# Two attention layers on eight cores: another order of work in the first layer's opening stage

## The chip, the cores and the metric

The kernel runs on the 8 cores of one Trainium2 chip, two dies of four cores each. Every core works on one image of the batch and shares nothing with the others. A time is the device time of one execution in microseconds (us), set by the slowest core. The median of three runs of the kernel before is 536.88 us (534.83 to 612.65).

## The reference

Two residual attention blocks follow each other on x of shape (8, 512, 32, 32), all in float32. Cut to one image, with 512 channels, 1024 positions, 8 heads of 64 and 32 groups of 16 channels:

```python
for layer in range(2):
    g = x.reshape(32, 16 * 1024)                       # GroupNorm over 16 channels x 1024 positions
    h = (g - g.mean(1)) * rsqrt(g.var(1) + 1e-5)
    h = h.reshape(512, 1024) * gamma[:, None] + beta[:, None]
    q, k, v = split(w_qkv @ h + b_qkv)                 # 3 x 512 x 1024, 8 heads of 64
    a = softmax(q.T @ k / 8)                           # per head, 1024 x 1024
    x = x + w_o @ (a @ v) + b_o
```

The second layer has another order of the rows of w_qkv, which the host lays out beforehand. "Layer 1" in the title of the change is the first of the two, index 0 in the program.

## The kernel before

**Tiles.** The 512 channels lie as four tiles (kt = 0 to 3) of 128 partitions by 1024 columns, each in two halves (n = 0, 1) of 512 columns. The residual x lives in `x_res`. A float32 product of TensorE is either made of raw float32 operands, which is two records of the profile for one product, or of three products of operands split in a high part (rounded, fp32r) and a low part (the difference): `w_hi`/`w_lo` and `h_hi`/`h_lo`, in `three()` at L983.

**The opening stage of layer 0** is what the change touches; everything behind it keeps its order. It has these steps for each channel tile:

- VectorE takes the statistics of each half (`half_stats`, L772) and joins them (`joined_stats`, L777 and L778).
- TensorE averages the means over the 16 channels of a group with a product of one column (`group_mean`, L1086), VectorE forms the spread (`gn_mean`, L784 to L787), TensorE averages that (`group_var`, L1093), and VectorE adds epsilon (`gn_var`, L793).
- GpSimd raises it to the power -1/2 (`rstd_of`, L531). VectorE makes `gain` and `shift` from it (`gn_gain`, L801 and L804).
- The normalized tile is written whole, in float32, to `probs[kt]`: half 0 by VectorE (`h_whole`, L810), half 1 by ScalarE (L602). ScalarE writes the high parts `h_hi` (L599). The low parts `h_lo` are whole less high: tiles 0 and 1 by GpSimd (L537), tiles 2 and 3 by VectorE (L817).
- TensorE accumulates the first head pair's k and q for both halves (`SUMMED[0]`, four items a tile) from the whole tile and the raw weights of chunk `QK0` (L1014). These are 4 tiles x 4 items = 16 products, 32 records.

Then TensorE goes through `mixed(0)`: eight v items of twelve products each (L983), with the maxima products of head 0 (L1052) between them. v needs the split weights of `WV0` and `WV1` and the low parts of h. ScalarE makes `w_hi` (L589); GpSimd makes `w_lo` (L525).

**What sets the order.** Each engine's list is written out by hand. On TensorE `GROUPS_AT` names the averages that are put ahead of item i of half n of tile kt, as (kt, n, i), and `WARM` the numbers of products of zeros (L1123) that fill TensorE before the first real ones. `POOL_START` is GpSimd's list. VectorE's and ScalarE's are in their `start()` functions. All waits are on counting semaphores, and every engine runs its list strictly in order. The first loads are issued by the SP queue (first half of x's tile 0, tile 1, the parameters, `QK0`, tiles 2 and 3, `WV0`, `WV1`) and one by ScalarE's queue (second half of tile 0).

Of the kernel before, what the change touches and what calls it, by code (L numbers as in the profile page):

```python
# [15 lines left out]
F32 = mybir.dt.float32  # L16
# [10 lines left out]
KT = C // P  # L27
# [26 lines left out]
WARM = {"first": 15, "mean": 2, "var": 3, "next": 1}  # L54
# [81 lines left out]
def head_slots():  # L136
# [31 lines left out]
GROUPS_AT = [{(0, 0, 1): [("var", 1)], (0, 1, 1): [("mean", 2)], (1, 0, 1): [("var", 2)], (1, 1, 1): [("mean", 3)], (2, 0, 1): [("var", 3)]},  # L168
# [7 lines left out]
    [("rstd", 0, 0), ("rstd", 1, 0), ("low", 0, 0), ("low", 0, 1), ("rstd", 2, 0), ("low", 1, 0), ("low", 1, 1), ("rstd", 3, 0), ("w", WV0, 0), ("w", WV0, 1), ("w", WV1, 0), ("w", WV1, 1)],  # L176
# [3 lines left out]
DVE_LOWS = [[(kt, n) for kt in range(KT) for n in range(HALVES) if (kt, n) not in lows] for lows in POOL_LOWS]  # L180
# [80 lines left out]
def splits_upto(chunk, n=HALVES - 1):  # L261

    return HALVES * (chunk - 1) + n + 1
# [14 lines left out]
def build(nc, x, weights, params, y):  # L278
# [8 lines left out]
    with ctx:  # L287
# [47 lines left out]
        beside_loaded = sem("beside_loaded")  # L335
        par_loaded = sem("par_loaded")
# [21 lines left out]
        h_whole_dve = sem("h_whole_dve")  # L358
# [22 lines left out]
        w_split = sem("w_split")  # L381
        h_lo_pool = sem("h_lo_pool")
# [41 lines left out]
        def h_whole_ready(layer, kt, n):  # L424

            if layer == 0:
                return (h_whole_act if n else h_whole_dve), kt + 1
            return h_whole_act, KT + HALVES * kt + n + 1
# [13 lines left out]
        def _(sp):  # L442
            def load_chunk(chunk):

                if chunk != BESIDE and STAGED.index(chunk) >= STAGES:
                    before = STAGED[STAGED.index(chunk) - STAGES]
                    if before == QK0:
                        sp.wait_ge(filled_act, upto("filled_act", 0, ("q", 0, HALVES - 1)))
                    else:
                        sp.wait_ge(w_split, splits_upto(before))  # L450
                sp.dma_start(landing(chunk)[:, :], weights[chunk // CHUNKS, chunk % CHUNKS]).then_inc(landed(chunk)[0], 16)
# [17 lines left out]
            sp.dma_start(par[:, :, :], params).then_inc(par_loaded, 16)  # L469
            load_chunk(QK0)  # L470
# [25 lines left out]
        def _(pool):  # L496
# [23 lines left out]
            def w_low(chunk, halves=range(HALVES)):  # L520

                slot = chunk % SLOTS
                for n in halves:
                    pool.wait_ge(w_hi_made, splits_upto(chunk, n))
                    gp.tensor_tensor(w_lo[:, slot, half_of(n)], landing(chunk)[:, half_of(n)],  # L525
                                     w_hi[:, slot, half_of(n)].bitcast(F32), ALU.subtract).then_inc(w_split, 1)
# [6 lines left out]
            def h_low(layer, kt, n):  # L533

                pool.wait_ge(h_hi_made, HALVES * (layer * KT + kt) + n + 1)
# [43 lines left out]
        def _(act):  # L579
# [24 lines left out]
            def normalize_h(layer, kt):  # L604

                act.wait_ge(shifts_made, layer * KT + kt + 1)
                if layer == 0:
                    h_whole(kt, HALVES - 1)
                    for n in range(HALVES):
                        h_high(kt, n)  # L610
                    return
# [47 lines left out]
            def start(layer):  # L659
                for kt in range(KT):  # L660
                    normalize_h(layer, kt)
                    if layer == 0 and kt in (1, 2):
                        whole_w_high(WV0 if kt == 1 else WV1)
                if layer == 0:
                    act.wait_ge(par_loaded, 16)
                places = SUMMED_BANK | dict(mixed(layer))
# [36 lines left out]
            act.dma_start(x_res[:, 0, half_of(1)], x[0:P, half_of(1)]).then_inc(x_half_loaded, 16)  # L703
            for layer in range(LAYERS):
# [28 lines left out]
        def _(dve):  # L733
# [73 lines left out]
            def h_whole(kt):  # L807

                dve.wait_ge(shifts_made, kt + 1)
                v.tensor_scalar(probs[kt][:, half_of(0)], x_res[:, kt, half_of(0)], gain[:, kt:kt + 1], shift[:, kt:kt + 1],  # L810
                                ALU.mult, ALU.add).then_inc(h_whole_dve, 1)

            def h_low(layer, kt, n):

                dve.wait_ge(h_hi_made, HALVES * (layer * KT + kt) + n + 1)
# [11 lines left out]
            def start(layer):  # L827
                if layer == 0:
# [37 lines left out]
                for kt, n in DVE_LOWS[layer]:  # L866
                    h_low(layer, kt, n)
# [100 lines left out]
        def _(pe):  # L968
# [17 lines left out]
            def split(layer, chunk, n=HALVES - 1):  # L986

                pe.wait_ge(w_split, splits_upto(layer * CHUNKS + chunk, n))
# [114 lines left out]
            def summed_item(layer, kt, item, first):  # L1103
# [8 lines left out]
                if kind == "k" and layer == 0:  # L1112
                    pe.wait_ge(*landed(QK0))
# [11 lines left out]
            def start(layer):  # L1125
                if layer == 0:
# [8 lines left out]
                    group_mean(layer, 1)  # L1135
                    warm(WARM["next"])
# [152 lines left out]
```

## Time and profile before

| | |
|---|---|
| runs | 534.83, 536.88, 612.65 us (median 536.88) |
| profiled execution | 534.33 us |
| its span, slowest core (core 6) | 532.6 us |
| spans of the 8 cores | 530.7 to 532.6 us |
| TensorE | 525.3 us busy, 99% of the span |
| VectorE, ScalarE, GpSimd | 368.5 (69%), 300.7 (56%), 257.9 (48%) us |

The span runs from a core's first instruction to its last, and the profiled execution's own time is 1.7 us more. PE is TensorE's matrix products, PEld its weight loads, DVE VectorE, ACT ScalarE, POOL GpSimd. In the rows of a timeline the first number is the start in us from the span's beginning, the second how long it lasted; an idle time before it and what ended it stand in brackets at the end. TensorE's products overlap in their records, so a step from start to start tells more than a duration.

### The profile page before, as it was taken

To read this page: it belongs to the slowest core of one execution; us is meant where nothing else is said; L and a number is where in the kernel's file an instruction comes from. 1 tells how busy PE (TensorE), PEld (TensorE's weight loads), DVE (VectorE), ACT (ScalarE), POOL (GpSimd) and SP (SyncE) were. 2 spreads that over 40 slices of the span, in tenths; PEclk is the share of its full clock that TensorE was granted. 3 is DMA by queue.
4 is the path that set the end of the run, shared out by engine and by line. 5 is a ranking of instruction groups with operands and counts; after the bars stand their busy time and mean duration, and the time that the engine had idled before them with its cause. 6 is when DMAs were issued, how large, how long until landed. Compare 5 with 4: busy or idle time off the path is not lost.

```text
span 532.6 us, 6566 instructions; the slowest of 8 cores (530.7 to 532.6 us)
## 1 busy us (share of the span) xinstructions
PE 525.3 (99%) x2325; PEld 328.6 (62%) x2325; DVE 368.5 (69%) x566; ACT 300.7 (56%) x519; POOL 257.9 (48%) x144
## 2 busy tenths in 40 slices
PE   7999999999999999999999999999999999999997
PEld 5478566656665665545788865665665566555465
DVE  5767727776787678858773963687668767884873
ACT  2754658447854775472167555854695469546410
POOL 3810481955297539480061019185809790947000
PEclk9999999999999999999999999999999999999999
DMA  8130010100010100031010001020001000000004
GB/s 238 41 80 1 2 39 16 45 5 16 21 41 9 52 21 0 13 87 41 0 41 0 1 0 41 0 62 0 22 2 58 0 22 6 15 0 21 0 1 158
DMA packets 8960, 16.18 MB, mean 30 GB/s; under 512 B 2144, under 2 KB 5216, under 8 KB 8928
## 3 DMA queue, kind: packets, MB, share of 16 engines
q1 hardware_dynamic: 8784, 15.50, 10.1%
q8 instruction: 19, 0.31, 0.2%
q10 hardware_dynamic: 144, 0.26, 0.1%
q14 instruction: 13, 0.11, 0.1%
HBM read 10.51 MB, written 2.10 MB: 24 GB/s over the span
## 4 chain that ended last, share of the span: by engine, by line
PE 97%; DMA 1%; DVE 1%; issue 0%; POOL 0%; SPq 0%; POOLq 0%
PE bank L983 31%; PE bank L1170 22%; PE bank L1155 13%; PE bank L1052 12%; PE bank L1160 11%; PE bank L1014 3%; PE bank L1058 2%; PE bank L1070 1%; DMA x_res<-x 1%; PE bank L1078 0%; PE bank L1064 0%; DVE stats L772 0%; PE bank L1093 0%; DVE x_res L824 0%; PE bank L1086 0%
## 5 line engine op out<-in xcount | busy, mean ns | idle before, releaser
L756 DVE TENSOR_REDUCE mx<-bank 128x1 f32<-128x512 f32 x256 | 163.8, 683 | 60.5 <-PE bank L1052 56.9
L692 ACT ACTIVATE probs<-bank 128x512 f32<-128x512 f32 x256 | 143.4, 598 | 88.2 <-PE bank L1160 81.9
L565 POOL TENSOR_TENSOR sum_pool<-sum_pool,probs 128x1024 f32<-128x1024 f32 x68 | 162.7, 2393 | 7.3 <-ACT probs L692 2.5
L1170 PE MATMUL bank<-probs,v_sb 128*64 128x512 f32 x512 | 124.4, 605 | 0.0
L565 POOL TENSOR_TENSOR sum_pool<-sum_dve,probs 128x1024 f32<-128x1024 f32 x14 | 33.2, 2371 | 176.2 <-ACT probs L692 163.2
L1155 PE MATMUL bank<-q_hh,k_lh 128*128 128x512 f32 x256 | 107.2, 419 | 0.0
L1160 PE MATMUL bank<-q_lm,k_h 65*128 65x512 f32 x256 | 101.6, 397 | 0.0
L1052 PE MATMUL bank<-k_lh,q_hh 128*128 128x512 f32 x256 | 82.0, 405 | 0.0
L1155 PEld LDWEIGHTS bank<-q_hh,k_lh 128*128 128x128 f32 x256 | 48.3, 189 | 40.7 <-issue 18.7
L1170 PEld LDWEIGHTS bank<-probs,v_sb 128*64 128x64 f32 x512 | 30.9, 136 | 57.7 <-issue 30.2
L1052 PEld LDWEIGHTS bank<-k_lh,q_hh 128*128 128x128 f32 x256 | 46.8, 190 | 22.5 <-DVE mx L756 11.5
L983 PE MATMUL bank<-h_hi,w_hi 128*128 128x512 f32 x144 | 56.6, 393 | 0.0
L983 PE MATMUL bank<-h_hi,w_lo 128*128 128x512 f32 x144 | 56.3, 391 | 0.0
L983 PE MATMUL bank<-h_lo,w_hi 128*128 128x512 f32 x144 | 56.1, 390 | 0.0
L1160 PEld LDWEIGHTS bank<-q_lm,k_h 65*128 65x128 f32 x256 | 48.5, 189 | 8.9 <-issue 0.6
L525 POOL TENSOR_TENSOR w_lo<-w_stage,w_hi 128x512 fp32r<-128x512 f32 x28 | 38.0, 1377 | 31.3 <-ACT w_hi L589 31.3
L748 DVE SCALAR_TENSOR_TENSOR q_lm<-bank,par,q_hh 64x512 fp32r<-64x512 f32 x32 | 23.9, 748 | 27.8 <-ACT q_hh L623 27.4
L651 ACT ACTIVATE q_lm<-bank 1x512 fp32r<-1x512 f32 x32 | 18.7, 586 | 28.7 <-PE bank L1058 28.4
L884 DVE TENSOR_TENSOR sum_dve<-probs 128x1024 f32<-128x1024 f32 x16 | 19.9, 1245 | 19.1 <-ACT probs L692 19.1
L983 PEld LDWEIGHTS bank<-h_lo,w_hi 128*128 128x128 f32 x144 | 27.0, 188 | 5.9
L983 PEld LDWEIGHTS bank<-h_hi,w_hi 128*128 128x128 f32 x144 | 27.1, 188 | 5.8
L983 PEld LDWEIGHTS bank<-h_hi,w_lo 128*128 128x128 f32 x144 | 27.1, 188 | 5.7
(79 smaller groups left out, 592.9 us busy)
## 6 DMA issues: line engine op xcount, KB each, us to landing
w_stage<-weights SPq DMA_DIRECT2D x15, 512.0 KB, 4.3
recips<-dens SPq DMA_DIRECT2D x96, 32.0 KB, 1.8
y<-x_res SPq DMA_DIRECT2D x8, 256.0 KB, 2.7
x_res<-x SPq DMA_DIRECT2D x3, 512.0 KB, 9.1
sum_pool<-weights SPq DMA_DIRECT2D x1, 512.0 KB, 12.8
x_res<-x ACTq DMA_DIRECT2D x1, 256.0 KB, 3.5
x_res<-x SPq DMA_DIRECT2D x1, 256.0 KB, 3.3
par<-params SPq DMA_DIRECT2D x1, 28.0 KB, 6.5
```

The source lines that it names most:

```text
L525: gp.tensor_tensor(w_lo[:, slot, half_of(n)], landing(chunk)[:, half_of(n)], w_hi[:, slot, half_of(n)].bitcast(F32), ALU.subtract).then_in ...
L565: gp.tensor_tensor(sum_pool[:, :], (sum_dve if first else sum_pool)[:, :], probs_of(layer, h, tile)[:, :], ALU.add).then_inc(adds_pool, 1)
L651: sc.activation(q_lm[STACK[a]][D:D + 1, half_of(n)], ps[0:1, :], ACT.Copy, scale=-1.0).then_inc(act_drained, 1)
L692: sc.activation(probs_of(layer, h, j)[:, half_of(n)], bank[SCORE_BANKS[g % 3]][:, :], ACT.Exp, scale=SCALE).then_inc(exps_done, 1)
L748: v.scalar_tensor_tensor(out=out, in0=ps[rows, :], scalar=bias, in1=hi.bitcast(F32), op0=ALU.add, op1=ALU.subtract).then_inc(dve_drained, 1)
L756: v.reduce_max(mx[:, t, n:n + 1], ps[:, :], axis=AX.X).then_inc(dve_drained, 1)
L884: v.tensor_tensor(sum_dve[:, :], so_far[:, :], probs_of(layer, h, tile)[:, :], ALU.add).then_inc(adds_dve, 1)
L983: done = mm(out, a, b, start=(first and i == 0), stop=(last and i == 2))
L1052: mm(out[:, :], q_hh[s][:, t * P:(t + 1) * P], k_lh[s][:, half_of(half)], start=True, stop=True).then_inc(filled_dve, 1)
L1155: mm(out, k_lh[s][:, keys], q_hh[s][:, half], start=True, stop=False)
L1160: mm(out, k_h1[s][:, keys], q_lm[s][:, half], start=False, stop=True).then_inc(scores_made, 1)
L1170: done = mm(o_ps[h % 2][rows_of(half), :], v_sb[:, j, h * D:(h + 1) * D], probs_of(layer, h, j)[:, half_of(half)], start=(j == 0), stop=(j ...
```

## The change

Seven edits, all in the opening stage of layer 0 and its loads:

1. `WARM` goes from 15, 2, 3, 1 products of zeros to 9, 1, 5 and none.
2. `GROUPS_AT`: the average of the means of tile kt+1 stands ahead of tile kt's first product, and that of its spread behind the first product. Before, the averages stood further back, and tile 1's mean average ahead of all products.
3. VectorE's list is reordered to go with it: mean and variance of a tile are taken in one go, with the statistics of the next tile behind them.
4. `h_whole` of VectorE is gone. ScalarE writes both halves (`ACT_H`), and the high parts of half 1 of tiles 2 and 3 come last on it.
5. `w_lo` of `WV0` and `WV1` goes from GpSimd to VectorE, mixed with the low parts of tiles 2 and 3 (`DVE_SPLITS`).
6. `QK0` is loaded in two halves, and the products of tiles 0 and 1 wait for the first only.
7. The parameters are loaded by ScalarE's queue behind its half of x, instead of by SP's between tile 1 and `QK0`.

```diff
-WARM = {"first": 15, "mean": 2, "var": 3, "next": 1}
+WARM = {"first": 9, "mean": 1, "var": 5}
-GROUPS_AT = [{(0, 0, 1): [("var", 1)], (0, 1, 1): [("mean", 2)], (1, 0, 1): [("var", 2)], (1, 1, 1): [("mean", 3)], (2, 0, 1): [("var", 3)]},
+GROUPS_AT = [{(0, 0, 0): [("mean", 1)], (0, 0, 1): [("var", 1)], (1, 0, 0): [("mean", 2)], (1, 0, 1): [("var", 2)],
+              (2, 0, 0): [("mean", 3)], (2, 0, 1): [("var", 3)]},
...
+DVE_SPLITS = [[("low", 2, 0), ("w", WV0, 0), ("w", WV0, 1), ("low", 3, 0), ("w", WV1, 0), ("w", WV1, 1), ("low", 2, 1), ("low", 3, 1)],
+              [("low", 3, 0), ("low", 3, 1)]]
...
+ACT_H = [("whole", 0, 0), ("whole", 0, 1), ("hi", 0, 0), ("hi", 0, 1), ("whole", 1, 0), ("whole", 1, 1), ("hi", 1, 0), ("hi", 1, 1),
+         ("whole", 2, 0), ("whole", 2, 1), ("hi", 2, 0), ("w", WV0, 0), ("w", WV0, 1),
+         ("whole", 3, 0), ("whole", 3, 1), ("hi", 3, 0), ("w", WV1, 0), ("w", WV1, 1), ("hi", 2, 1), ("hi", 3, 1)]
...
-            sp.dma_start(par[:, :, :], params).then_inc(par_loaded, 16)
-            load_chunk(QK0)
+            sp.dma_start(landing(QK0)[:, half_of(0)], weights[0, QK0][:, half_of(0)]).then_inc(first_w_half, 16)
+            sp.dma_start(landing(QK0)[:, half_of(1)], weights[0, QK0][:, half_of(1)]).then_inc(landed(QK0)[0], 16)
...
             act.dma_start(x_res[:, 0, half_of(1)], x[0:P, half_of(1)]).then_inc(x_half_loaded, 16)
+            act.dma_start(par[:, :, :], params).then_inc(par_loaded, 16)
...
-                    half_stats(layer, 1, 0)
                     gn_mean(layer, 0)
-                    half_stats(layer, 1, 1)
                     gn_var(layer, 0)
-                    joined_stats(layer, 1)
                     for kt in range(KT):
+                        if kt != 1 and kt + 1 < KT:
+                            half_stats(layer, kt + 1, 0)
                         gn_gain(layer, kt)
-                        h_whole(kt)
+                        if kt == 1:
+                            half_stats(layer, kt + 1, 0)
                         if kt + 1 < KT:
+                            half_stats(layer, kt + 1, 1)
+                            joined_stats(layer, kt + 1)
                             gn_mean(layer, kt + 1)
-                        if kt + 2 < KT:
-                            half_stats(layer, kt + 2, 0)
-                            half_stats(layer, kt + 2, 1)
-                        if kt + 1 < KT:
                             gn_var(layer, kt + 1)
-                        if kt + 2 < KT:
-                            joined_stats(layer, kt + 2)
...
                 if kind == "k" and layer == 0:
-                    pe.wait_ge(*landed(QK0))
+                    pe.wait_ge(first_w_half, 16)
+                    if kt >= 2:
+                        pe.wait_ge(*landed(QK0))
...
                     warm(WARM["var"])
-                    group_mean(layer, 1)
-                    warm(WARM["next"])
```

GpSimd's list loses its last four entries, the `w_lo` of both chunks. The semaphores follow (`v_w_split`, `h_hi_ready`, `split_ready`).

TensorE, from its first instruction to the averages of tile 2, before. `h_lo` as an operand marks the products of zeros, `meanvar` and `spread_sq` the averages, `probs0` and `probs1` the whole h of tiles 0 and 1:

```order
L1123 MATMUL bank4<-h_lo 128x512 x15
L1086 MATMUL bank6<-meanvar,group_avg 128x1
L1123 MATMUL bank4<-h_lo 128x512 x2
L1093 MATMUL bank7<-spread_sq,group_avg 128x1
L1123 MATMUL bank4<-h_lo 128x512 x3
L1086 MATMUL bank6<-meanvar,group_avg 128x1
L1123 MATMUL bank4<-h_lo 128x512
L1014 MATMUL bank5<-probs0,w_stage0 128x512
L1093 MATMUL bank7<-spread_sq,group_avg 128x1
L1014 MATMUL bank0<-probs0,w_stage0 128x512
L1014 MATMUL bank1<-probs0,w_stage0 128x512
L1086 MATMUL bank6<-meanvar,group_avg 128x1
```

And now:

```order
L1145 MATMUL bank4<-h_lo 128x512 x9
L1106 MATMUL bank6<-meanvar,group_avg 128x1
L1145 MATMUL bank4<-h_lo 128x512
L1113 MATMUL bank7<-spread_sq,group_avg 128x1
L1145 MATMUL bank4<-h_lo 128x512 x5
L1106 MATMUL bank6<-meanvar,group_avg 128x1
L1034 MATMUL bank5<-probs0,w_stage0 128x512
L1113 MATMUL bank7<-spread_sq,group_avg 128x1
L1034 MATMUL bank0<-probs0,w_stage0 128x512
L1034 MATMUL bank1<-probs0,w_stage0 128x512
L1034 MATMUL bank2<-probs0,w_stage0 128x512
L1106 MATMUL bank6<-meanvar,group_avg 128x1
```

The mean average of tile 2 has moved behind the fourth product of tile 0, where it stood behind the third, and six products of zeros are gone ahead of the first average.

VectorE, from the joined statistics of tile 0 to the first step behind tile 0's shift, before:

```order
L778 BN_AGGR meanvar<-stats 128x2
L772 BN_STATS stats<-x_res 128x6
L784 TENSOR_TENSOR diff<-meanvar,bank6 128x1
L785 TENSOR_SCALAR minus_mean<-bank6 128x1
L787 TENSOR_SCALAR spread_sq<-diff,meanvar 128x1
L772 BN_STATS stats<-x_res 128x6
L793 TENSOR_SCALAR veps<-bank7 128x1
L777 MEMSET pace 128x1
L778 BN_AGGR meanvar<-stats 128x2
L801 TENSOR_SCALAR gain<-rstd,par 128x1
L804 TENSOR_SCALAR shift<-minus_mean,gain,par 128x1
L810 TENSOR_SCALAR probs0<-x_res,gain,shift 128x512
```

And now:

```order
L799 BN_AGGR meanvar<-stats 128x2
L805 TENSOR_TENSOR diff<-meanvar,bank6 128x1
L806 TENSOR_SCALAR minus_mean<-bank6 128x1
L808 TENSOR_SCALAR spread_sq<-diff,meanvar 128x1
L814 TENSOR_SCALAR veps<-bank7 128x1
L793 BN_STATS stats<-x_res 128x6
L822 TENSOR_SCALAR gain<-rstd,par 128x1
L825 TENSOR_SCALAR shift<-minus_mean,gain,par 128x1
L793 BN_STATS stats<-x_res 128x6
L798 MEMSET pace 128x1
L799 BN_AGGR meanvar<-stats 128x2
```

Tile 1's second half of statistics and their joining have moved from ahead of tile 0's gain to behind its shift, and the whole h of half 0 has left this engine.

## Rows read from the trace of the kernel before

**Rows 1.** Spans and clocks of cores, us and share of full clock.
```profile
core 0: 530.7 us, clock 1.000
core 1: 532.4 us, clock 0.999
core 3: 532.2 us, clock 0.999
core 6: 532.6 us, clock 0.997
```
**Rows 2.** Timeline of TensorE, core 1, the opening stage.
```profile
1.51 5.81 PE L1123 MATMUL bank<-h_lo 128*128 128x512 f32 x15 [1.51 <-DVE h_lo L917]
8.66 0.35 PE L1086 MATMUL bank<-meanvar,group_avg 128*128 128x1 f32 x2 [1.33 <-DVE meanvar L778]
...
9.81 0.94 PE L1123 MATMUL bank<-h_lo 128*128 128x512 f32 x3
...
12.16 1.10 PE L1014 MATMUL bank<-probs,w_stage 128*128 128x512 f32 x2 [0.95 <-DVE probs L810]
13.09 0.28 PE L1093 MATMUL bank<-spread_sq,group_avg 128*128 128x1 f32 x2
...
16.85 1.10 PE L1014 MATMUL bank<-probs,w_stage 128*128 128x512 f32 x2 [0.57 <-DVE probs L810]
...
21.66 0.28 PE L1093 MATMUL bank<-spread_sq,group_avg 128*128 128x1 f32 x2
...
27.54 0.79 PE L983 MATMUL bank<-w_hi,h_hi 128*128 128x512 f32 x1
```
**Rows 3.** Timeline of TensorE, core 0.
```profile
15.05 1.10 PE L1014 MATMUL bank<-probs,w_stage 128*128 128x512 f32 x2 [0.28 <-DVE probs L810]
...
25.74 0.80 PE L983 MATMUL bank<-w_hi,h_hi 128*128 128x512 f32 x1
```
**Rows 4.** Timeline of VectorE, core 1.
```profile
6.98 1.29 DVE L772 BATCH_NORM_STATS2 stats<-x_res 128x6 f32<-128x512 f32 x2 [3.51 <-DMA x_res<-x]
8.31 0.20 DVE L778 BATCH_NORM_AGGREGATE meanvar<-stats 128x2 f32<-128x12 f32 x1
...
10.03 0.14 DVE L793 TENSOR_SCALAR veps<-bank 128x1 f32<-128x1 f32 x1
...
11.16 0.27 DVE L804 TENSOR_SCALAR shift<-minus_mean,gain,par 128x1 f32<-128x1 f32 x1
...
13.21 1.29 DVE L772 BATCH_NORM_STATS2 stats<-x_res 128x6 f32<-128x512 f32 x2 [0.83 <-DMA x_res<-x]
14.41 0.14 DVE L793 TENSOR_SCALAR veps<-bank 128x1 f32<-128x1 f32 x1
...
21.98 0.16 DVE L793 TENSOR_SCALAR veps<-bank 128x1 f32<-128x1 f32 x1 [1.14 <-PE bank L1093]
22.81 0.21 DVE L801 TENSOR_SCALAR gain<-rstd,par 128x1 f32<-128x1 f32 x1 [0.67 <-POOL rstd L531]
23.05 0.27 DVE L804 TENSOR_SCALAR shift<-minus_mean,gain,par 128x1 f32<-128x1 f32 x1
```
**Rows 5.** Timeline of TensorE, core 6.
```profile
10.90 1.66 PE L1014 MATMUL bank<-probs,w_stage 128*128 128x512 f32 x2 [0.94 <-DVE probs L810]
...
12.64 2.99 PE L1014 MATMUL bank<-probs,w_stage 128*128 128x512 f32 x4
15.46 0.28 PE L1086 MATMUL bank<-meanvar,group_avg 128*128 128x1 f32 x2
```
**Rows 6.** Stretches of core 6: start:end, length, busy by engine, granted clock, DMA share, GB/s.
```profile
11.40:14.60 3.20, 3.20 (x7) 1.55 (x6) 2.25 (x8) 1.26 (x3) 1.38 (x2) 0.50 1.00 307
```
**Rows 7.** Core 1, ScalarE and VectorE by line: ns min/median/max.
```profile
L602 ACT ACTIVATE probs<-x_res,shift,gain x4: 813/814/814, 11.5 to 23.4; 128x512 f32<-128x512 f32 x4
L817 DVE TENSOR_TENSOR h_lo<-probs,h_hi x6: 678/1222/1776, 24.2 to 284.8; 128x512 fp32r<-128x512 f32 x6
```
**Rows 8.** Core 1, the load of QK0, issued at 2.2: KB, us to landing.
```profile
w_stage<-weights SPq DMA_DIRECT2D x1, 512.0 KB, 9.0
```

More of the change, by code:

```diff
@@ L175 @@
 POOL_START = [
-    [("rstd", 0, 0), ("rstd", 1, 0), ("low", 0, 0), ("low", 0, 1), ("rstd", 2, 0), ("low", 1, 0), ("low", 1, 1), ("rstd", 3, 0), ("w", WV0, 0), ("w", WV0, 1), ("w", WV1, 0), ("w", WV1, 1)],
+    [("rstd", 0, 0), ("rstd", 1, 0), ("low", 0, 0), ("low", 0, 1), ("rstd", 2, 0), ("low", 1, 0), ("low", 1, 1), ("rstd", 3, 0)],
     [("w", CHUNKS + WV1, 0), ("rstd", 0, 0), ("w", CHUNKS + WV1, 1), ("low", 0, 0), ("rstd", 1, 0), ("low", 0, 1), ("low", 1, 0),
@@ L179 @@
 POOL_LOWS = [[(kt, n) for what, kt, n in order if what == "low"] for order in POOL_START]
-DVE_LOWS = [[(kt, n) for kt in range(KT) for n in range(HALVES) if (kt, n) not in lows] for lows in POOL_LOWS]
+DVE_SPLITS = [[("low", 2, 0), ("w", WV0, 0), ("w", WV0, 1), ("low", 3, 0), ("w", WV1, 0), ("w", WV1, 1), ("low", 2, 1), ("low", 3, 1)],
+              [("low", 3, 0), ("low", 3, 1)]]
+DVE_LOWS = [[(kt, n) for what, kt, n in order if what == "low"] for order in DVE_SPLITS]
+ACT_H = [("whole", 0, 0), ("whole", 0, 1), ("hi", 0, 0), ("hi", 0, 1), ("whole", 1, 0), ("whole", 1, 1), ("hi", 1, 0), ("hi", 1, 1),
+         ("whole", 2, 0), ("whole", 2, 1), ("hi", 2, 0), ("w", WV0, 0), ("w", WV0, 1),
+         ("whole", 3, 0), ("whole", 3, 1), ("hi", 3, 0), ("w", WV1, 0), ("w", WV1, 1), ("hi", 2, 1), ("hi", 3, 1)]
+ACT_HIGHS = [(kt, n) for what, kt, n in ACT_H if what == "hi"]
 TILES = {"dve": [[1]] * (LAST - 1) + [[1, 2], list(range(1, JT))],
@@ L449, in load_chunk @@
                     else:
-                        sp.wait_ge(w_split, splits_upto(before))
+                        sp.wait_ge(*split_ready(before))
                 sp.dma_start(landing(chunk)[:, :], weights[chunk // CHUNKS, chunk % CHUNKS]).then_inc(landed(chunk)[0], 16)
@@ L659, in start @@
             def start(layer):
[L660 to L663, printed above, removed]
                 if layer == 0:
+                    for what, i, n in ACT_H:
+                        if what == "w":
+                            w_high(i, n)
+                        elif what == "hi":
+                            h_high(i, n)
+                        else:
+                            act.wait_ge(shifts_made, i + 1)
+                            h_whole(i, n)
                     act.wait_ge(par_loaded, 16)
+                else:
+                    for kt in range(KT):
+                        normalize_h(layer, kt)
                 places = SUMMED_BANK | dict(mixed(layer))
@@ L805, in gn_gain, with w_low @@
                                 par[:, layer, BETA + kt:BETA + kt + 1], ALU.mult, ALU.add).then_inc(shifts_made, 1)
[L807 to L811, printed above, removed]
+            def w_low(chunk, n):
+                dve.wait_ge(w_hi_made, highs_upto(chunk, n))
+                v.tensor_tensor(w_lo[:, chunk % SLOTS, half_of(n)], landing(chunk)[:, half_of(n)],
+                                w_hi[:, chunk % SLOTS, half_of(n)].bitcast(F32), ALU.subtract).then_inc(v_w_split, 1)
             def h_low(layer, kt, n):
-                dve.wait_ge(h_hi_made, HALVES * (layer * KT + kt) + n + 1)
+                dve.wait_ge(*h_hi_ready(layer, kt, n))
                 dve.wait_ge(*h_whole_ready(layer, kt, n))
@@ L865, in start @@
                     gn_gain(layer, KT - 1)
-                for kt, n in DVE_LOWS[layer]:
-                    h_low(layer, kt, n)
+                for what, i, n in DVE_SPLITS[layer]:
+                    if what == "low":
+                        h_low(layer, i, n)
+                    else:
+                        w_low(i, n)
                 places = SUMMED_BANK | dict(mixed(layer))
```

28 lines of the change are left out of this document (14 added, 14 removed).

## The prediction

> **What bounds the kernel now.** I read the spans of the cores first [rows 1]: the slowest, cores 6, 1 and 3, end 1.5 to 1.9 us behind core 0. Then I looked for where they lose that, in TensorE's timeline of core 1 and core 0 [rows 2, 3]. From the first v product on, TensorE runs almost without a gap to the end: span less start of that product is 532.4 - 27.54 = 504.9 us on core 1 and 530.7 - 25.74 = 505.0 on core 0. So what the change does to a core is what it does to the start of its first v product, "v0" below, as long as nothing behind it stalls anew. The stretch in front also has a fixed part: from tile 1's first product to v0 both cores take 10.69 us (16.85 to 27.54, 15.05 to 25.74), which are 24 records and three averages with no gap. The time is therefore set by when tile 1's first product can start.
>
> On core 1 that goes back to x. The statistics of tile 0 start only at 6.98, on the landing of x [rows 4], and mean average 0 follows at 8.66 [rows 2]. The change touches nothing before that but the order of small loads. Core 6 had early data and lost its lead otherwise: after 0.94 us without work ahead of 10.90, TensorE's granted clock was 0.50 from 11.40 to 14.60, its 1.2 GHz level, and tile 0 took 4.56 us to the average at 15.46, about 1.6 us more than at 2.4 GHz (half of 3.2) [rows 5, 6].
>
> The profiled execution took 534.33 us, 1.7 us above its longest span and 2.6 us under the median of the runs shown. I sum against 534.33. A measurement of this kernel can tell about 2% (10.7 us) from no change.
>
> **The change part by part, on core 1.**
>
> *Up to tile 0's shift.* Between mean average 0 and epsilon 0 VectorE had tile 1's statistics in its list. They are behind now, which brings epsilon 0 forward by at most 0.05 us, since the spread average (9.56, some 0.35 us to its result) already bounded it at 9.9 against 10.03. Tile 0's shift ends at 11.43 before, at 11.38 now.
>
> *Mean average 1 ahead of the first product.* This is the price of the new order. Behind the shift VectorE has one half's statistics, the joining, and then TensorE the average. With two halves that path takes 8.66 - 6.98 = 1.68 us; one half less (1.29 / 2) leaves 1.04. The average is at 12.45, the first real product 0.2 us behind, as the next product followed mean average 0, at 12.65. Before it was at 12.16: 0.5 us lost. ScalarE's whole h takes 0.81 us [rows 7] from 11.4 and is ready at 12.2, so it hides behind that.
>
> *Spread average 1 behind the first product, all of tile 1's values in one go.* This is the gain. One product is 0.93 us (12.16 to 13.09), so the average is at 13.58. From an average to the end of the shift took 21.66 to 23.32 = 1.66 us with a free VectorE. Before, epsilon 1 had to wait behind tile 2's statistics until 14.41, which themselves waited for x until 13.21. Now tile 1's shift ends at 15.24 and the statistics of tile 2 run behind it, both halves: 0.03 + 1.68 us, mean average 2 at 16.95, tile 1's first product at 17.15. It was at 16.85, so 0.3 us of loss remain. The gain of 0.5 us at the shift (15.75 before: 14.41 and the 1.34 from 21.98 to 23.32) is given back because the average of the means now stands in front of the product.
>
> *Tiles 1 to 3.* From spread average 2 to mean average 3 the path is 1.66 + 0.03 + 1.04 = 2.73 us plus about 0.05 for the half of statistics put into the wait for GpSimd; TensorE has one average (0.14) and three products of 0.83 (seven in the 5.74 us from behind the average at 21.66 to 27.54), 2.63 us. That is 0.15 us of idling. Tile 3's whole h is ready 1.66 + 0.03 + 0.81 = 2.5 us behind its average, under 2.63. So v0 starts at 17.15 + 10.69 + 0.15 = 27.99, 0.45 us later than before, if TensorE runs at full rate.
>
> *Fewer products of zeros.* On core 1 fifteen of them take 5.81 us, a spacing of 0.39 us, the three later ones 0.94 us, a spacing near 0.25 [rows 2]: TensorE starts slow and gets fast somewhere in the fifteen. Nine at the slow spacing end near 5.4. Then it has nothing for 3.3 us until 8.66, where 1.33 us stood before, then one more product, five from about 9.8 to 12, and a gap. No row shows what rate this leaves, so the bounds are: no loss, and the half rate through the whole of tile 0. The nearest row is core 6's, where one gap of 0.94 us came before 3.2 us at the lower level, and I take that. At the half rate the first product takes 0.83 us more, spread average 1 is at 14.41, and all behind it moves along: mean average 2 at 17.8, tile 1's product at 18.0, v0 at 28.85, 1.3 us later than before. TensorE's own work in tile 0 (3.6 us at full rate, 12.65 to 16.2, and 1.6 more) ends by 17.8 too, just hidden in that wait. If the half rate lasts all of tile 0, the work is 7.2 us, tile 1 starts near 19.9, and v0 near 30.7: 3.2 us later.
>
> The Trainium skill, "TensorE: Matmul & The Clock Gate", section "What's actually happening", says that the throttled state is the default and that activity releases it. The slow start of the fifteen products agrees, although the granted clock shows 0.999 for that core. By that rule alone the six products taken away are the ones that bought the full rate, and the sum would be the one with the half rate.
>
> *The loads.* On core 1 QK0 lands at 2.2 + 9.0 = 11.2 us [rows 8], ahead of 12.65, so its halves are worth nothing there. The parameters are needed at 10.9 by VectorE's gain, as before, and now follow x's second half-tile on ScalarE's queue; they are a small transfer.
>
> *ScalarE and VectorE up to v0.* The split of WV1's second half is the last that v0 needs, for its fourth tile, 2.1 us into its 2.8. Tile 3's shift ends at 23.8 (full rate). ScalarE has five steps behind it, at most 0.81 us each, VectorE one more of 0.68 (the shortest of its low parts, [rows 7]): 28.6, against 27.99 + 2.1 = 30.1. The cover is 1.5 us. GpSimd's four splits are off its list. VectorE is done with its eight before the maxima, as before. Cost nothing.
>
> Sum: core 1's span 532.4 + 1.3 = 533.7 us, the longest now, and with 1.7 us around it 535.4 us. Core 0's gain (it starts tile 1 at 15.05, and VectorE no longer waits for x's second tile inside tile 0's averages) is hidden, as its end is 1.7 us ahead of core 1's.
>
> **The rivals.**
>
> *Full rate all the way.* For it speaks that core 1 kept 2.4 GHz over gaps of 1.33 and 0.95 us [rows 2], and that six products still run between 9 and 12 us. Against it speak core 6 and the gap of 3.3 us. Core 1 ends at 532.4 + 0.45 = 532.85: 534.6 us.
>
> *Faster, since x lands otherwise.* With the parameters out of SP's queue and less between the loads, the late cores may get x earlier. Against: tile 0's two halves are issued first in either version, and core 1 waited 3.51 us for them. If half of the 1.7 us between core 1 and core 0 goes, and the clock holds, the longest span is 532.85 - 0.85 = 532.0: 533.7 us.
>
> *Slower, since VectorE's low parts run at the long duration.* They take 0.68 us at best and 1.78 at most [rows 7]; the long ones ran beside GpSimd's. If GpSimd works beside the six that v0 waits for, they take 10.7 us from 23.8, end at 34.4, and v0's fourth tile waits 4.3 us: with the half rate 539.7 us. It decides from about two overlapped steps on (1.1 us each against a cover of 1.5). Against it: GpSimd's list is empty behind the fourth rstd until the first sum.
> The skill's page "SBUF — State Buffer", section "Who interferes with whom", says that a VectorE instruction with two SBUF inputs contends with a GpSimd one that reads SBUF. The two durations agree.
>
> **How the numbers follow.** Half rate on a late core (forecast, 535.4 us): 0.48. Full rate (534.6): 0.27. x earlier (533.7): 0.17. VectorE's low parts late (539.7): 0.08. The runs shown differ by 2 us with the same kernel, which I add on both sides of the first three. The range is 532.8 to 538.2 us; its top takes in the half rate through all of tile 0 (532.4 + 3.2 + 1.7 = 537.3). No case reaches 2%: faster 0.01, same 0.97, slower 0.02.
>
> **What would show it.** Core 1 or another core with late x: first real product 0.4 to 0.6 us later than 12.16 for the same landing of x (steps 1 and 2 right); mean average 2 some 3.4 us behind spread average 1 (step 3 right); first product of tile 0 near 1.8 us instead of 0.93 (the rate); v0 near 28.9, and 505 us from there to the end. The forecast is wrong if the granted clock holds at 1.00 and products of tile 0 keep a step of 0.83, if the slowest core's v0 starts before 27.5, or if the 505 us change.

## The result and the profile after

The changed kernel takes 536.61 us (median of 20 executions, 536.31 to 613.93), the kernel before beside it 535.15 us (20 executions, 533.95 to 612.65). Executions in which a whole die ran slow, 2 of these 20, are left out of every ratio and every count of cores. The ratio is 1.0028, with a 95% interval from 1.0019 to 1.0038: slower by about 1.5 us, far under the 2% bound, but more than the measurement is uncertain. The forecast was 535.4 us, a rise of 0.25 us over 535.15. The profiled execution took 537.19 us, 1.7 us above its longest span.

Spans and clocks of the cores, to be held against [rows 1]:

```profile
core 0: 533.8 us, clock 0.994
...
core 2: 530.8 us, clock 1.000
core 3: 535.5 us, clock 0.990
...
core 6: 534.2 us, clock 1.000
```

A mean clock of 0.990 over 535.5 us is about 10.7 us at half rate. Over 18 executions, 67 of the 144 core records have a mean clock of 0.998 or less, 23 of them of 0.992 or less, and each execution has at least one such core. Of the kernel before, three sets of 32 to 34 executions gave 44 of 272, 34 of 256 and 45 of 264 at 0.998 or less, and in all three a single record at 0.992 or less. The median of the longest span is 534.8 us now, and 533.25, 532.9 and 533.2 in the three sets of before.

TensorE's timeline of core 3, start, length, and in brackets the idle time ahead, against [rows 2]:

```profile
1.51 4.21 PE L1145 MATMUL bank<-h_lo 128*128 128x512 f32 x9 [1.51 <-DVE h_lo L937]
8.38 0.35 PE L1106 MATMUL bank<-meanvar,group_avg 128*128 128x1 f32 x2 [2.66 <-DVE meanvar L799]
8.60 0.48 PE L1145 MATMUL bank<-h_lo 128*128 128x512 f32 x1
...
9.74 2.48 PE L1145 MATMUL bank<-h_lo 128*128 128x512 f32 x5
12.33 0.56 PE L1106 MATMUL bank<-meanvar,group_avg 128*128 128x1 f32 x2
12.75 2.05 PE L1034 MATMUL bank<-probs,w_stage 128*128 128x512 f32 x2
14.60 0.43 PE L1113 MATMUL bank<-spread_sq,group_avg 128*128 128x1 f32 x2
14.88 5.00 PE L1034 MATMUL bank<-probs,w_stage 128*128 128x512 f32 x6
19.72 0.28 PE L1106 MATMUL bank<-meanvar,group_avg 128*128 128x1 f32 x2
19.86 1.10 PE L1034 MATMUL bank<-probs,w_stage 128*128 128x512 f32 x2
...
30.52 0.79 PE L1003 MATMUL bank<-w_hi,h_hi 128*128 128x512 f32 x1
```

The same core by stretches: start:end, length, busy by engine, granted clock, DMA share, GB/s, against [rows 6]:

```profile
4.50:9.00 4.50, 1.84 (x6) 0.82 (x5) 1.71 (x7) 0.00 (x0) 0.89 (x1) 1.00 0.85 236
9.00:12.70 3.70, 3.38 (x10) 2.32 (x10) 2.29 (x9) 1.32 (x2) 0.55 (x1) 0.51 0.98 297
12.70:19.00 6.30, 6.30 (x10) 2.98 (x11) 2.50 (x10) 4.16 (x7) 3.01 (x3) 0.50 0.45 160
...
19.80:23.60 3.80, 3.80 (x13) 1.87 (x12) 2.51 (x10) 1.10 (x2) 2.24 (x3) 1.00 0.00 0
```

Nine products of zeros end at 5.7, TensorE has nothing for 2.66 us until 8.38, and from 9.0 on the granted clock is at half, the 1.2 GHz level, until behind 19.0. All of tile 0 lies in it: 12.75 to 19.72, 7.0 us. The products of tile 1 have their old pace (two records in 1.10 us, as in [rows 2]). VectorE of that core, against [rows 4]:

```profile
16.32 1.28 DVE L793 BATCH_NORM_STATS2 stats<-x_res 128x6 f32<-128x512 f32 x2
17.64 0.20 DVE L799 BATCH_NORM_AGGREGATE meanvar<-stats 128x2 f32<-128x12 f32 x1
...
20.04 0.15 DVE L805 TENSOR_TENSOR diff<-meanvar,bank 128x1 f32<-128x1 f32 x1 [2.19 <-PE bank L1106]
```

Tile 2's statistics are joined at 17.84, and TensorE comes to them only at 19.72: it bounds tile 0 by its own work.

Core 6 shows a mean clock of 1.000, and yet its first product of tile 0 is as slow as core 3's. Behind its mean average 0 (at 7.92) it has:

```profile
8.34 0.77 PE L1145 MATMUL bank<-h_lo 128*128 128x512 f32 x1
...
9.49 2.48 PE L1145 MATMUL bank<-h_lo 128*128 128x512 f32 x5
...
12.49 2.05 PE L1034 MATMUL bank<-probs,w_stage 128*128 128x512 f32 x2
```

Its single product behind mean average 0 takes 0.77 us, where core 3's, at 8.60, took 0.48, and its five take 2.48 us, as long as core 3's at a granted 0.51. The nine ahead of them took 4.21 us on both cores, which is the same step of 0.43 us. So the rows show two ways of losing the rate. Core 3 had gained it by 8.60 and lost it behind the gap. Core 6 shows no product at full rate before tile 0 at all. Core 7 is like core 6 (five products in 2.48 us, the first product of tile 0 in 2.05, a mean clock of 1.000), and it had no idle time ahead of its mean average 0: there no gap can have taken the rate.

Of the four cores that get x early, core 2 keeps the full rate. Its TensorE, against [rows 3]:

```profile
5.92 0.56 PE L1106 MATMUL bank<-meanvar,group_avg 128*128 128x1 f32 x2 [0.20 <-DVE meanvar L799]
...
25.89 0.79 PE L1003 MATMUL bank<-w_hi,h_hi 128*128 128x512 f32 x1
```

In this execution cores 0, 3, 5 and 6 got x late (first average at 7.77 to 8.38), the others early (5.79 to 5.98). From that average to v0 the late ones took 21.11, 22.14, 20.57 and 21.29 us; core 1 before took 18.88 [rows 2]. The early ones took 20.65 (core 1), 19.97 (core 2), 20.86 (core 4) and 21.29 us (core 7). So the short fill slows three of them too, but they end at 531.5 to 532.0 us, ahead of the late ones.

### The profile page after: what moved, and what is told of

The parts are those of the page before. It is cut to its first block, busy times and chain, and to the rows that moved or that the text cites. A ratio compares the mean times of both kernels' runs of the same rounds, so it can differ in the third digit from the quotient of the medians.

```text
span 535.5 us, 6555 instructions; the slowest of 8 cores (530.8 to 535.5 us)
## 1 busy us (share of the span) xinstructions
PE 527.6 (99%) x2319; PEld 329.2 (61%) x2319; DVE 364.8 (68%) x566; ACT 303.6 (57%) x523; POOL 251.5 (47%) x140
## 4 chain that ended last, share of the span: by engine, by line
PE 98%; DMA 1%; DVE 1%; issue 0%
PE bank L1003 31%; PE bank L1190 22%; PE bank L1175 13%; PE bank L1072 12%; PE bank L1180 11%; PE bank L1034 3%; PE bank L1078 2%; PE bank L1090 1%; DMA x_res<-x 1%; PE bank L1145 0%; PE bank L1098 0%; PE bank L1084 0%; PE bank L1113 0%; PE bank L1106 0%; DVE stats L793 0%; DVE x_res L845 0%
## 5 line engine op out<-in xcount | busy, mean ns | idle before, releaser
L543 POOL TENSOR_TENSOR w_lo<-w_stage,w_hi 128x512 fp32r<-128x512 f32 x26 | 35.3, 1375 | 31.3 <-ACT w_hi L607 31.3
L904 DVE TENSOR_TENSOR sum_dve<-probs 128x1024 f32<-128x1024 f32 x16 | 19.9, 1243 | 19.3 <-ACT probs L712 19.3
```

The lines of the kernel that those rows point to most:

```text
L904: v.tensor_tensor(sum_dve[:, :], so_far[:, :], probs_of(layer, h, tile)[:, :], ALU.add).then_inc(adds_dve, 1)
```

## The experiments

Ratios are to the kernel before, run on the same chip beside the experiments of a group (e1 to e4, e5 to e8, e9 to e12; three chips). The times are medians of all executions. "Low cores" counts the records of cores with a mean clock of 0.998 or less; as cores 6 and 7 above show, a core at 1.000 can have run tile 0 at half rate all the same, so the count is a lower bound. D is the time from the first mean average to v0, in the one profiled execution.

| kernel | us | ratio, 95% interval | low cores | D of late cores |
|---|---|---|---|---|
| changed | 536.61 | 1.0028 [1.0019, 1.0038] | 67 of 144 | 20.6 to 22.1 |
| e1 changed, fill 15, 2, 5 | 534.35 | 0.9976 [0.9958, 0.9993] | 9 of 96 | 19.0; one 20.2 |
| e3 changed, fill 16, 4, 12 | 534.53 | 0.9981 [0.9965, 0.9996] | 0 of 88 | 19.3 to 19.4 |
| e2 before, fill 9, 1, 5, 0 | 535.25 | 0.9991 [0.9975, 1.0007] | 49 of 88 | 19.1 to 20.4 |
| e4 before, fill 16, 4, 3, 5 | 534.10 | 0.9968 [0.9952, 0.9985] | 1 of 88 | 18.2 to 20.0 |
| e5 changed, fill 9, 1, 7 | 535.25 | 1.0009 [0.9996, 1.0022] | 34 of 96 | 19.6 to 20.3 |
| e6 changed, fill 15, 1, 5 | 535.08 | 1.0002 [0.9985, 1.0020] | 8 of 80 | 18.9 to 19.0 |
| e7 e1 with the loads of before | 533.92 | 0.9979 [0.9967, 0.9992] | 3 of 96 | 18.9 to 19.0; one 20.2 |
| e8 before with the new loads | 536.68 | 1.0024 [1.0009, 1.0038] | 34 of 88 | 18.3 to 22.3 |
| e9 changed with the loads of before | 536.39 | 1.0023 [1.0008, 1.0037] | 29 of 80 | 20.7 to 21.7 |
| e10 e1, two splits back on GpSimd | 534.99 | 0.9991 [0.9976, 1.0005] | 12 of 88 | 19.0; two 20.2 |
| e11 e4 with the new loads | 534.50 | 0.9989 [0.9975, 1.0004] | 6 of 96 | 18.3 to 19.6 |
| e12 changed, old loads, fill 16, 3, 6 | 534.27 | 0.9977 [0.9963, 0.9991] | 1 of 72 | 18.9 to 19.0 |

### The fill or the order: e1 to e4

Theory A: the missing products of zeros cost the time. Theory B: the new order does.

```diff
-WARM = {"first": 9, "mean": 1, "var": 5}
+WARM = {"first": 15, "mean": 2, "var": 5}
```

> The new order with 15, 2 and 5 products of zeros instead of 9, 1 and 5. Theory A (the fill): the kernel lost its time because TensorE ran tile 0 at its 1.2 GHz level, and it did so because too few products of zeros stand ahead. Then the granted clock stays near 1.00 on most cores, tile 0 takes 3.6 to 4.3 us from its first product to the mean average of tile 2 instead of up to 7.1, and the time is within 0.5 us of the kernel before (ratio 0.999 to 1.001). Theory B (the order): the loss is that an average now stands ahead of each tile's first product; then nothing changes against the new kernel, ratio 1.003.

e3 has more still, `{"first": 16, "mean": 4, "var": 12}`:

> The new order with 16, 4 and 12 products of zeros, which fill the gap up to the mean average of tile 1 at full rate. Theory A (the fill): no core shows a clock under 0.999, first product to mean average 2 in 4.3 us (3.6 of work and the wait for VectorE), longest span about 532.9 us, ratio 1.000 against the kernel before, 0.997 against the new one. If the rate is low at the start on some core, the 12 take 5 us there and delay the average of tile 1, which costs up to 2 us. Theory B (the order): ratio 1.003.

The kernel before with the short fill (e2) and with a long one (e4):

```diff
-WARM = {"first": 15, "mean": 2, "var": 3, "next": 1}
+WARM = {"first": 9, "mean": 1, "var": 5, "next": 0}
```
```diff
-WARM = {"first": 15, "mean": 2, "var": 3, "next": 1}
+WARM = {"first": 16, "mean": 4, "var": 3, "next": 5}
```

> The old order with 9, 1, 5 and 0 products of zeros. Theory A (the fill): cores fall to a granted clock of 0.50 in tile 0, mean clocks of 0.990 to 0.996, and the time grows by 1.2 to 1.5 us (ratio 1.002 to 1.003). Theory B (the order): ratio 1.000.

> The old order with 16, 4, 3 and 5 products of zeros, so that the gap of 0.95 us ahead of the first product is nearly filled. Theory A (the fill): the drops of single cores like core 6's in the profile of before go, longest span 532.4 us instead of 532.6 to 534, ratio 0.998 to 0.999. Theory B (the order): ratio 1.000.

One line takes 2.3 us from the changed kernel by the medians and 2.8 us by the ratios, more than theory A expected; e3 and e4 too came out lower than its figures. TensorE of a late core (core 0) in e1:

```profile
1.51 6.42 PE L1145 MATMUL bank<-h_lo 128*128 128x512 f32 x15 [1.51 <-DVE h_lo L937]
7.92 0.35 PE L1106 MATMUL bank<-meanvar,group_avg 128*128 128x1 f32 x2
...
11.89 1.10 PE L1034 MATMUL bank<-probs,w_stage 128*128 128x512 f32 x2
12.83 0.28 PE L1113 MATMUL bank<-spread_sq,group_avg 128*128 128x1 f32 x2
...
16.09 0.35 PE L1106 MATMUL bank<-meanvar,group_avg 128*128 128x1 f32 x2 [0.29 <-DVE meanvar L799]
16.30 1.10 PE L1034 MATMUL bank<-probs,w_stage 128*128 128x512 f32 x2
...
26.95 0.79 PE L1003 MATMUL bank<-w_hi,h_hi 128*128 128x512 f32 x1
```

On this core the fifteen reach to the first average, and tile 0 takes 4.2 us to average 2 instead of 7.0. D is 19.0 us, so the new order at full rate costs next to nothing against core 1's 18.88 (the late cores before had 18.15 to 19.24), and gains nothing: e4, the old order with hardly a low core, is no slower (the intervals overlap). Twelve products of zeros where five stand cost 0.35 us of D in e3, and still beat the half rate. The cause stands on a second pair as well: e9 and e12, on one chip, have the new order and the old loads and differ in the fill alone, 1.0023 [1.0008, 1.0037] against 0.9977 [0.9963, 0.9991].

e2 missed theory A's 1.002 to 1.003. In the old order the same short fill lowers as many cores (49 of 88) but costs nothing that can be told. Only 4 of the 88 are at 0.992 or less, against 23 of 144 in the new order. Its core 4, TensorE:

```profile
9.43 2.48 PE L1123 MATMUL bank<-h_lo 128*128 128x512 f32 x5
11.71 0.42 PE L1086 MATMUL bank<-meanvar,group_avg 128*128 128x1 f32 x2
11.99 2.05 PE L1014 MATMUL bank<-probs,w_stage 128*128 128x512 f32 x2
...
16.73 0.28 PE L1086 MATMUL bank<-meanvar,group_avg 128*128 128x1 f32 x2
```

The half rate is there (2.05 us for the first product), but average 2, which stands one product earlier in this order, comes 4.7 us behind it. At full rate that is 2.9 us (10.66 to 13.53 on core 0 before), so the half rate adds 1.9 us, against 2.8 in the changed kernel (7.0 and e1's 4.2). Mean average 1 follows the five products of zeros at once here; in the changed kernel it also needs one more half of statistics. Core 3's stands 2.6 us behind the start of the five, core 4's here 2.3. On core 3 that need leaves only 0.1 us idle, though, since the five themselves end at 12.22; on core 2, at full rate, it is 1.77 us. How long the half rate lasts thus differs between the orders, and whether that wait sets it is the next question.

### What prolongs it, and which products count: e5, e6

```diff
-WARM = {"first": 9, "mean": 1, "var": 5}
+WARM = {"first": 9, "mean": 1, "var": 7}
```

> The changed kernel with seven products of zeros behind spread average 0 in place of five, the first nine and the one as they are. It asks why half rate costs more in the new order (core 3 ran tile 0 at half rate for 10 us) than in the old one with the same nine (runs e2). Theory G (the wait for mean average 1, 0.4 to 0.6 us without work right ahead of the first product, keeps TensorE down longer): with the gap filled, hardly any core's mean clock is at 0.991 any more, the half rate lasts 6 us at most, ratio 0.9985 to 0.9995. Theory F (the nine ahead of the first average decide alone): as many cores at 0.991 and 0.9945 as in the changed kernel (48 of 144), ratio 1.002 to 1.004, the two added products cost up to 0.5 us at half rate.

Two products in the wait ahead of mean average 1 take 1.4 us off by the medians, 1.0 by the ratios. No core is at 0.992 or less (0 of 96). Core 3, with a first gap much like that of the changed kernel:

```profile
8.13 0.56 PE L1106 MATMUL bank<-meanvar,group_avg 128*128 128x1 f32 x2 [2.41 <-DVE meanvar L799]
...
9.69 3.33 PE L1145 MATMUL bank<-h_lo 128*128 128x512 f32 x7
12.83 0.42 PE L1106 MATMUL bank<-meanvar,group_avg 128*128 128x1 f32 x2
13.11 1.32 PE L1034 MATMUL bank<-probs,w_stage 128*128 128x512 f32 x2
14.26 0.28 PE L1113 MATMUL bank<-spread_sq,group_avg 128*128 128x1 f32 x2
14.40 2.82 PE L1034 MATMUL bank<-probs,w_stage 128*128 128x512 f32 x6
```

Six records of tile 0 take 2.82 us, not 5.00. The seven in 3.33 us have the step of 0.43 us, and this core's mean clock is 0.999: it is a case like core 6's above, in which the full rate now comes within the first product. The count of long stretches is theory G's. Its ratio (0.9985 to 0.9995) was missed, as 34 of 96 cores still fall for a shorter time and the added zeros push mean average 1 back. So what follows the first average has a say in how long tile 0 runs at half rate; this run does not part the filled gap from the added work itself, and on core 3 of the changed kernel there was hardly a gap to fill.

```diff
-WARM = {"first": 9, "mean": 1, "var": 5}
+WARM = {"first": 15, "mean": 1, "var": 5}
```

> The changed kernel with fifteen products of zeros ahead of the first average, but one behind it as in the change (15, 1, 5). Theory F (only the number ahead of the first average matters, as it sets how long TensorE stands still before that average): the same as with 15, 2, 5, ratio 0.9965 to 0.9985. Rival (the one product between the averages counts as well): some cores fall to half rate, ratio 0.999 to 1.001.

The ratio of 1.0002 lies in the rival's range. The number of low records speaks for theory F: 8 of 80 as against 9 of 96 in e1. How low they are speaks for the rival: 5 of the 80 are at 0.9955 or less, none of e1's 96 and none of e7's 96. Four executions without a low core took 533.93 us and six with one 535.81; in e1 the latter took 534.79. The profiled execution, with its D of 18.9 to 19.0, is one without a low core and says nothing on this. The intervals of e1 and e6 overlap, so whether the product between the averages counts stays open; the first fifteen do the most.

### The loads: e7, e8, e9, e11

e7 is e1, and e9 the changed kernel, with this undone; e8 is the kernel before, and e11 is e4, with it done:

```diff
-            sp.dma_start(par[:, :, :], params).then_inc(par_loaded, 16)
-            load_chunk(QK0)
+            sp.dma_start(landing(QK0)[:, half_of(0)], weights[0, QK0][:, half_of(0)]).then_inc(first_w_half, 16)
+            sp.dma_start(landing(QK0)[:, half_of(1)], weights[0, QK0][:, half_of(1)]).then_inc(landed(QK0)[0], 16)
...
+            act.dma_start(par[:, :, :], params).then_inc(par_loaded, 16)
```

> The changed kernel with 15, 2, 5 products of zeros and all loads as before the change: the parameters on SyncE's queue behind x's tile 1, QK0 in one piece. Theory L (moving the parameters off that queue brings x to the late cores some 0.3 us earlier; their mean average 0 is near 7.8 to 8.0 with the new loads, 8.2 to 8.7 before): late cores' first average at 8.2 to 8.6, ratio 0.9982 to 0.999. Rival, as the prediction had it (loads cost and give nothing): first average at 7.7 to 8.0 on the late cores, ratio 0.997 to 0.998 as with 15, 2, 5.

> The kernel before with only the loads of the change: the parameters on ScalarE's queue, QK0 in two halves. Theory L (x 0.3 us earlier on the late cores): ratio 0.999 to 0.9995, late cores' first average at 7.8 to 8.0. Rival (loads change nothing): ratio 0.9997 to 1.0003.

Theory L fell. The late cores' first average is at 7.6 to 8.2 with old loads (e7) and 7.7 to 8.0 with new ones (e1). On some of them the fifteen products, not x, set it (core 0 of e1 has no idle time ahead of it), but with nine products it is the same: 7.8 to 8.1 with old loads (e9) and 7.8 to 8.4 with new ones. e8 missed both of its expectations: in the old order the new loads cost about what the whole change costs. VectorE, and then TensorE, of core 7 in e8:

```profile
7.54 0.20 DVE L780 BATCH_NORM_AGGREGATE meanvar<-stats 128x2 f32<-128x12 f32 x1
...
9.09 0.69 DVE L774 BATCH_NORM_STATS2 stats<-x_res 128x6 f32<-128x512 f32 x1 [1.35 <-DMA x_res<-x]
9.70 0.14 DVE L786 TENSOR_TENSOR diff<-meanvar,bank 128x1 f32<-128x1 f32 x1
```
```profile
7.89 0.35 PE L1088 MATMUL bank<-meanvar,group_avg 128*128 128x1 f32 x2 [1.16 <-DVE meanvar L780]
...
10.20 0.38 PE L1095 MATMUL bank<-spread_sq,group_avg 128*128 128x1 f32 x2 [1.39 <-DVE spread_sq L789]
...
12.79 2.05 PE L1016 MATMUL bank<-probs,w_stage 128*128 128x512 f32 x2 [0.84 <-DVE probs L812]
14.63 0.42 PE L1095 MATMUL bank<-spread_sq,group_avg 128*128 128x1 f32 x2
14.92 3.68 PE L1016 MATMUL bank<-probs,w_stage 128*128 128x512 f32 x4
18.44 0.28 PE L1088 MATMUL bank<-meanvar,group_avg 128*128 128x1 f32 x2
```

VectorE is done with tile 0 and stands still for tile 1 of x until 9.09; the step behind, tile 0's spread, needs nothing of it. On core 1 before, VectorE took that tile up at 8.43, without idle time, right behind the 8.31 of [rows 4]. Over the late cores it does so at 8.2 to 8.5 before and, waiting for x, at 8.6 to 9.1 in e8. The spread average comes 2.3 us behind the mean average, TensorE has 1.39 us without work, and tile 0 falls to half rate, though fifteen products of zeros stood ahead.

> The changed kernel as it is (9, 1, 5 products of zeros), but with all loads as before the change. In the old order the new loads alone cost 0.24% (run e8: tile 1 of x lands later, VectorE holds tile 0's spread back behind its statistics, and the gap takes TensorE to half rate on 34 of 88 cores); with fifteen products and the new order they cost nothing (e1 against e7). Theory F (the change's loss is the fill's, the loads are harmless in the new order since VectorE no longer waits for tile 1 inside tile 0's averages): ratio 1.002 to 1.0035, half of the cores below full rate. Rival L (the loads decide here too): ratio 0.9985 to 1.0005.

> The kernel before with the loads of the change, and 16, 4, 3, 5 products of zeros as in e4. It parts what the new loads cost in the old order (e8, +0.24%) into rate and lateness. Theory R (all of it is half rate): no core below 0.998, ratio 0.9965 to 0.998 as with old loads (e4, 0.9968). Rival T (tile 1 of x is late, and that time is lost at any rate): ratio 0.9985 to 1.000.

e9's ratio is theory F's: the order that takes up tile 1 only behind tile 0's epsilon hardly feels the loads. It is not deaf to them: on core 0 of the changed kernel VectorE still waits 0.50 us for tile 1 of x. e11 lands between its two expectations. By the ratios a long fill wins back 1.9 us of e8's kernel, and 1.1 us remain to e4 (0.4 by the medians), with intervals that overlap. Rate is the larger part of what the loads cost in the old order; whether lateness is the rest stays open.

### The splits, and a kernel with all of it: e10, e12

```diff
-    ... ("low", 1, 0), ("low", 1, 1), ("rstd", 3, 0)],
+    ... ("low", 1, 0), ("low", 1, 1), ("rstd", 3, 0), ("w", WV0, 0), ("w", WV0, 1), ("w", WV1, 0), ("w", WV1, 1)],
...
-DVE_SPLITS = [[("low", 2, 0), ("w", WV0, 0), ("w", WV0, 1), ("low", 3, 0), ("w", WV1, 0), ("w", WV1, 1), ("low", 2, 1), ("low", 3, 1)],
+DVE_SPLITS = [[("low", 2, 0), ("low", 3, 0), ("low", 2, 1), ("low", 3, 1)],
```

> The changed kernel with 15, 2, 5 products of zeros, and the low parts of the two v chunks' weights back on GpSimd, as before the change; VectorE keeps its four low parts of h. Theory N, as the prediction had it (this step costs and gives nothing, since all of them are done before v0 needs them): v0 unchanged, 505 us behind it, ratio 0.997 to 0.9985 as with 15, 2, 5. Rival V (beside GpSimd's, VectorE's low parts of h take 1.2 us and more and v0's fourth tile waits): a gap in TensorE inside the first v item, 0.5 us or more, ratio 0.999 to 1.000.

VectorE of core 3 in e10, and of core 3 in the changed kernel:

```profile
23.68 1.31 DVE L836 TENSOR_TENSOR h_lo<-probs,h_hi 128x512 fp32r<-128x512 f32 x1
26.07 0.69 DVE L836 TENSOR_TENSOR h_lo<-probs,h_hi 128x512 fp32r<-128x512 f32 x1 [1.07 <-ACT h_hi L615]
27.81 2.39 DVE L836 TENSOR_TENSOR h_lo<-probs,h_hi 128x512 fp32r<-128x512 f32 x2 [1.05 <-ACT h_hi L615]
```
```profile
26.27 0.68 DVE L838 TENSOR_TENSOR h_lo<-probs,h_hi 128x512 fp32r<-128x512 f32 x1
26.87 1.28 DVE L831 TENSOR_TENSOR w_lo<-w_stage,w_hi 128x512 fp32r<-128x512 f32 x2
...
29.26 1.28 DVE L831 TENSOR_TENSOR w_lo<-sum_pool,w_hi 128x512 fp32r<-128x512 f32 x2
```

Three of the four low parts take 1.2 to 1.3 us when GpSimd has splits of its own, and 0.64 to 0.69 when it hasn't. No gap follows in TensorE's first v item: from v0 to the end core 3 takes 504.9 us (532.8 - 27.93). The number lies in rival V's range and its mechanism isn't in the trace. Eight of the eleven executions have a low core (535.03 us), the other three take 534.12; in e1, on another chip, six (534.79) and six (533.83). Part of the ratio's rise over e1 is thus that more executions have a low core; why they have, and the 0.3 us between the others, stays open.

> The version that the runs so far point to: new order and splits, loads as before, products of zeros 16, 3, 6, so that no core leaves full rate and none waits for zeros by over 0.2 us. Theory F: all cores at 0.999 or more, mean average 0 to first v product 19.0 to 19.2 us, ratio 0.997 to 0.9985. Rival (the more zeros, the more they delay the averages): 19.3 us or more, ratio 0.9985 to 1.000.

e12 meets theory F but for one record of 72 at 0.998, with D at 18.9 to 19.0, and is faster than both kernels; it is no better than e1, e7 or the old order with a long fill, e4.

## Why the prediction was right and wrong

**Right: v0 carries the time.** Core 3 takes 535.5 - 30.52 = 505.0 us behind it, core 2 504.9, as 504.9 and 505.0 before [rows 1 to 3].

**Right: the steps of the new order up to spread average 1.** Counted from the mean average of tile 0, the forecast had the first product at 3.99 us and spread average 1 at 4.92 us; core 0 of e1, at full rate, has 3.97 and 4.91. Mean average 2 came at 8.17, not 8.29, and tiles 1 to 3 took 10.65 us with no idling instead of 10.69 and 0.15. So the order costs about 0.15 us of D against core 1, not 0.45. All this holds at full rate; in the changed kernel the late cores had the first product at 4.26 to 4.57 us.

**Wrong: the term "fewer products of zeros".** That the short fill leaves TensorE at half rate in tile 0 was the forecast's, and it was mis-sized. The 3.2 us of half rate of core 6 before [rows 5, 6] stood for a stretch that now lasted some 6 us on core 0 and 10 us on core 3. With 3.2 us the loss stays in the first product (0.85 us of D) and "TensorE's own work in tile 0 ... just hidden in that wait". With 6 to 10 us that work is the end that comes last (the 2.19 us for which VectorE waited on core 3). The measured loss against 19.03 is 1.5, 2.1, 2.3 and 3.1 us on the four late cores. The last is near the bound given (7.2 us of work, v0 near 30.7): measured 7.0 us and 30.52. Of core 3's 3.1 us some 2.8 arose in tile 0 and 0.4 ahead of it (first product at 4.37 us against 3.97), where the averages and the five products of zeros ran at half rate too; the forecast put nothing there. The nearest row was of a kernel with fifteen products ahead and one gap of 0.94 us; the text itself named a gap of 3.3 us ahead of it here. With gaps so much longer the step should have been taken near the bound. The forecast's other thought, that the six products taken away may be the ones that bought the full rate, is what cores 6 and 7 show; the row that it took, of a rate lost over a gap, is no measure for that. Why the half rate lasts 10 us on core 3 and some 6 on core 0 stays open.

The Trainium skill, "TensorE: Matmul & The Clock Gate", section "What's actually happening", has activity release the throttle. On core 3 the release came late: its TensorE was busy for 9.7 of the 10.0 us from 9.0 to 19.0 at a granted 0.50 to 0.51. On the cause the trace agrees with the rule: with the longer fill of e1 core 0 keeps the full rate through tile 0, and on core 6 of the changed kernel, with nine, no product reaches it before tile 0.

**Wrong: the sum's base.** The forecast was built on one execution of 534.33 us, so that its 535.4 lay below the 536.88 shown as the median before (of three executions, one of 612.65) and 0.25 us above the 535.15 measured beside the change, where the change cost 1.5 us. In spans, the forecast added 1.1 us to a longest span of 532.6, that of one execution. The median longest span of the kernel before is 532.9 to 533.25, so a part of the forecast's rise was already there. From 533.2 the change added 1.6 us. The two steps that were off partly cancel: 0.3 us too much for the order, 0.7 to 2.3 us too little for the rate. That the forecast came within 1.2 us of 536.61 owes something to this luck. The range does not follow from its own rule: 2 us on both sides of 533.7 to 535.4 give 531.7 to 537.4, not 532.8 to 538.2.

**The loads: right in this change, not for its reason.** They cost nothing that can be told here (e7, e9). But x's tile 1 does land later, and in the old order that alone cost 0.24%. What covers most of it is the reordered VectorE list, which the forecast named only for a gain of core 0.

**Right: ScalarE's and VectorE's splits.** Each low part took 0.64 to 0.69 us, and nothing in v0's item waited.

**The rivals.** Full rate all the way did not happen in any of the 18 executions. x earlier through the loads: no. VectorE's low parts beside GpSimd's: the two durations are as described, and with the splits where the change puts them they do not meet. Half rate through all of tile 0, which stood in the range only as a bound and had no chance of its own, is what core 3 did.

## What to carry to other kernels

Products that fill a wait at the start are not waste to be trimmed by count: look at the core whose data come last, and at whether TensorE has reached full rate and keeps it until the real work. In the new order seven fewer (e1 against the changed kernel) cost over 2 us of the whole; in the old order a like cut (e2) cost nothing that could be told, so the worth of a fill has to be measured in the order that it stands in. And before a low term is taken from the nearest row of a trace, ask whether the condition of that row (a gap of 0.9 us) is the condition of the change (2.7 us); if not, the bound is the better estimate. When two changes are in one package, each can hide the other's price: the new list pays for the new loads, and the short fill eats what both could give.

## What was not expected of the hardware

- The granted clock fell after the gap, when TensorE had work again: on core 3 the stretch from 4.5 to 9.0, with 2.66 us of idling in it, shows 1.00, the next, with 3.38 us busy of 3.70, shows 0.51. The nine products ahead of the gap had all kept the step of 0.43 us; the single one at 8.60, in the gap's wake, took 0.48 us.
- It stayed down there for 10 us of nearly unbroken float32 products (9.7 us busy).
- The record does not always show it. Core 6 of the changed kernel has a clock of 1.000, and its first product lasted 2.05 us like core 3's; D was 21.29 us. The same holds for its core 7 and for cores 3 and 7 of e9 (D 21.44 and 21.68, clock 1.000).
- In each pair of cores one gets x late, first average near 8 us against 5.8 in the changed kernel, and which one it is differs between executions.
